# A mixture-of-experts stage in plain float32 products in place of products of high and low parts

## The chip, the core and the metric

The kernel runs on one core of a Trainium2 chip. A core has TensorE (PE for its matmuls, PEld for its weight loads), VectorE (DVE), ScalarE (ACT), GpSimd (POOL) and SyncE (SP), each with a queue of its own that runs in order; they meet only in semaphores. The metric is the device time of one execution in microseconds (us), lower is better.

## The reference, cut to what matters

A transformer block on 16 sequences of 256 tokens, 128 features wide. Its first half is attention with 16 heads of 8 and a relative bias; its second half is a mixture of 8 experts of which each token takes two. Only the experts' products are changed.

```python
x = x + ga * attention(h)                       # 16 x 256 x 128
h = layernorm(x) * (1 + cb) + sb
logits = silu(h @ rw1 + rb1) @ rw2 + rb2        # 8 experts
k_logits, k_index = top_k(logits, 2)
k_prob = softmax(k_logits)
for e in range(8):
    we = sum(where(k_index == e, k_prob, 0.0))
    out += we[:, None] * (silu(xf @ w1[e] + b1[e]) @ w2[e] + b2[e])   # w1[e]: 128 x 512, w2[e]: 512 x 128
x = x + gb * out
```

## The kernel before, in words

**Attention.** A loop over 16 batches (b) of 8 steps (p), with two heads to a step. In each step PE turns exponentials, computes scores and distance products, and works off one entry of a hand-written list of projections (M_SLOTS) and of transposes (X_SLOTS). DVE adds the bias and takes the maximum (L1393), and copies distance products to a stage (L1348); ACT takes exponentials (L750) and copies them back (L761). SP's queue writes the stage to DRAM and reads it back shifted (`write`, `read`). POOL prepares the parts of Q and K (`stack`), normalises, multiplies for the router's silu (`mix`), and scatters finished rows of each token to slots_d in DRAM by expert (`send`).

**The experts' weights, prepared during attention.** Once in each batch SP loads a 128x512 piece of w1 or w2 (`load_piece`, L442), POOL makes from it a high part and a low part in float32r (`split_piece`, L566 and L568), and one batch later SP stores both to pairs_d (`store_piece`, L446). After the last batch SP waits for the last store before it loads anything of the expert stage.

**The expert stage.** The rows of an expert are worked off in 29 jobs of 384 rows (JOBS, ET). A job's inputs are loaded by SP: the rows (`load_x`), and the high and low parts of its expert's two matrices (`load_up`, `load_down`), four jobs deep. A job has 8 parts on PE: `go_up` of four slices k, each three float32r matmuls (high by high, high by low, low by high) into one of two PSUM buffers psH; then `go_down` of the job before, again four slices of three matmuls. Behind `go_up(j, 1)` stands `turn_x(j + 1)` (three transposes), ahead of `go_down(j - 1, 0)` stands `turn_y(j - 2)` (three more). `go_up(j, k)` waits for the silu of slice k - 2. ACT makes of each slice the silu F (`unit`, L820) and its high part FH (`split_f`, L828), and of x the high part xH (L809); DVE makes the low parts FL (L1537) and xL (L1530), adds the second bias (`add_bias`, L1544), and ACT copies the turned result out (`rows_out`, L814). POOL scatters it with three indirect DMAs per job (L652). The first 9 jobs (FULL) are planned from the first 12 batches, so that they start while the last batches' router is still at work: the order of that mixture is written out by hand at the end of each engine's program (`closing`, `closing_extra`, `parts`). PE's and DVE's queues both hold router work and expert work there.

**The end.** SP loads the results back, ACT and DVE weigh and add the two experts of each token, POOL adds the residual, SP stores.

Of the kernel before, what the change touches and what calls it, by code (L numbers as in the profile page):

```python
# [5 lines left out]
B, S, E = 16, 256, 128  # L6
# [118 lines left out]
def program(nc, q, Wq, bq, Wk, bk, Wv, bv, Wo, bo, rel, rw1, rb1, rw2, rb2, w1, b1, w2, b2, c,  # L125
# [3 lines left out]
    with ExitStack() as ctx:  # L129
# [33 lines left out]
        pairs_d = nc.dram_tensor("pairs_d", (EXP, 2, 128, 2, HID), FP, kind="Internal").ap()  # L163
        block = ctx.enter_context(nc.Block(no_gpsimd_drain=True))

        def sm(name):
# [4 lines left out]
                  ahead, rw1_s, rb1T, rw2_s, rb2T, w1, w2, pairs_d, rows, slot_u, earlier, ones,  # L171
# [19 lines left out]
def attention(nc, block, sm, planned, x_v, X, ident, modT, mv, rstd, Wq, bq, Wk, bk, Wv, bv, Wo, bo, rel, c, wmod,  # L191
              ahead, rw1_s, rb1T, rw2_s, rb2T, w1, w2, pairs_d, rows, slot_u, earlier, ones,
# [3 lines left out]
    with ctx:  # L196
# [47 lines left out]
        raw = t("raw", [128, HID])  # L244
        pair = t("pair", [128, 2, HID], FR)
        one = t("one", [128, HID])
# [62 lines left out]
        with ExitStack() as weight_tiles:  # L309
            wUp = weight_tiles.enter_context(nc.sbuf_tensor("wUp", [128, DEEP, 2, HID], FR))  # L310
            wDown = weight_tiles.enter_context(nc.sbuf_tensor("wDown", [128, DEEP, 2, HID], FR))
# [3 lines left out]
        xH = t("xH", [128, 2, ET], FR)  # L315
        xL = t("xL", [128, 2, ET], FR)
        F = t("F", [128, 2, HK, ET])
        yE = t("yE", [128, 2, ET])
        FH = t("FH", [128, 2, HK, ET], FR)
        FL = t("FL", [128, 2, HK, ET], FR)  # L320
# [5 lines left out]
        def pt(name, shape):  # L326
# [32 lines left out]
        raw_in, one_done, pair_high, pair_done, pair_out = (  # L359
            sm("raw_in"), sm("one_done"), sm("pair_high"), sm("pair_done"), sm("pair_out"))  # L360
# [17 lines left out]
        x_turned, x_high, x_low, rows_known = sm("x_turned"), sm("x_high"), sm("x_low"), sm("rows_known")  # L378
        up, silu, high, low, down, y_biased, y_turned, y_rows = (
            sm("up"), sm("silu"), sm("high"), sm("low"), sm("down"), sm("y_biased"), sm("y_turned"),  # L380
            sm("y_rows"))
# [23 lines left out]
        def _(sp):  # L405
# [69 lines left out]
            def load_up(j):  # L475
                e = of_tile(sp, j)
                past(sp, up, HK * (j + 1 - DEEP))
                sp.dma_start(wUp[:, j % DEEP, :, :].bitcast(FP),
                             pairs_d[bass.ds(e, 1), 0].rearrange("a p s h -> p (a s) h")).then_inc(up_in[j % DEEP], 16)

            def load_down(j):
                e = of_tile(sp, j)
                past(sp, down, j + 1 - DEEP)
                sp.dma_start(wDown[:, j % DEEP, :, :].bitcast(FP),
                             pairs_d[bass.ds(e, 1), 1].rearrange("a p s h -> p (a s) h")).then_inc(down_in[j % DEEP], 16)
# [45 lines left out]
        def _(pool):  # L531
# [44 lines left out]
            then(pool.memset(one[:], 1.0))  # L576
# [81 lines left out]
            for b in range(B):  # L658
# [31 lines left out]
                split_piece(b)  # L690
# [24 lines left out]
        def _(act):  # L715
# [108 lines left out]
            def split_f(j, k):  # L824
                act.wait_ge(silu, HK * j + k + 1)
                if k == 0:
                    past(act, down, j - 1)
                act.activation(FH[:, j % 2, k, :], F[:, j % 2, k, :], ACT.Copy).then_inc(high, 1)  # L828

            def weighted_part(c):  # L830
                act.wait_ge(loaded[c], 32)
                if c == 0:
                    act.wait_ge(x_low, JOBS)
# [9 lines left out]
            def part(j, k):  # L843
                if k < HK and j < JOBS:
# [4 lines left out]
                    if k == 1 and j + 1 < JOBS:  # L849
                        split_x(j + 1)  # L850
                    if k > 0:
                        split_f(j, k - 1)
                elif k == HK and j < JOBS:
                    split_f(j, HK - 1)
# [900 lines left out]
```

## Time and profile before

| | |
|---|---|
| time, median of 3 runs | 702.54 us (700.85 to 704.95) |
| the profiled execution's own time | 700.75 us |
| its span, first to last instruction | 699.0 us |
| PE busy, DVE busy, ACT busy, POOL busy | 590.3, 567.4, 574.0, 479.2 us |
| mean granted TensorE clock | 0.958 of full |

The trace is one execution. Its times are from the first instruction; 1.75 us of the profiled execution's own time lie outside the span. A PE record's length includes the time in which its result travels, so that two matmuls in a row overlap in the records, and what a matmul costs in a stream is the distance from its start to the next one's start. A clock of 1.00 is 2.4 GHz, 0.50 is 1.2 GHz.

### The profile page before, as it was taken

The numbers are of one execution on the slowest core, as the hardware profiler recorded it, in microseconds if no ns is written. First come the engines' busy times: TensorE is split into PE (matmuls) and PEld (weight loads), VectorE is DVE, ScalarE is ACT, GpSimd is POOL, SyncE is SP. The second block draws the span as 40 slices with busy tenths as digits, with TensorE's granted clock in tenths as the row PEclk, the third lists the DMA queues.
The fourth block names the chain that finished last, engine by engine and source line by source line (L and its number), as shares of the span: only waits on it lengthen the run. The fifth ranks groups of instructions, "written<-read, shape, count | busy, mean of one in ns | idle before, by whom it ended". The sixth has DMA issues, their size and how long they took to land. (4 is left out here: it accounts for less than half of the span.)

```text
span 699.0 us, 17826 instructions
## 1 busy us (share of the span) xinstructions
PE 590.3 (84%) x4964; PEld 441.5 (63%) x4964; DVE 567.4 (81%) x1974; ACT 574.0 (82%) x1712; POOL 479.2 (69%) x585
## 2 busy tenths in 40 slices
PE   5577798998889889889888988979788999999940
PEld 4444465666656656566665666646577999999840
DVE  6698988988989989989998998997598566666526
ACT  4167899898988989889899898989777789898724
POOL 2771865955879778797787977866366777565645
PEclk9679999999999999999999999999999999999965
DMA  5999788797888888879788888885777998988138
GB/s 143 306 227 306 221 269 269 231 278 236 250 266 241 266 244 259 262 236 276 239 251 277 240 264 244 267 254 155 235 242 242 328 320 275 287 266 272 51 94 267
DMA packets 183286, 172.25 MB, mean 246 GB/s; under 512 B 18115, under 2 KB 167396, under 8 KB 183190
## 3 DMA queue, kind: packets, MB, share of 16 engines
q1 hardware_dynamic: 177926, 162.54, 76.3%
q0 software_dynamic: 4832, 8.44, 3.5%
q8 instruction: 42, 0.69, 0.4%
q14 instruction: 54, 0.44, 0.2%
q10 hardware_dynamic: 432, 0.14, 0.1%
HBM read 97.94 MB, written 74.63 MB: 247 GB/s over the span
## 5 line engine op out<-in xcount | busy, mean ns | idle before, releaser
L750 ACT ACTIVATE P<-NS,nmax 128x256 f32<-128x256 f32 x512 | 254.3, 505 | 42.4 <-DVE nmax L1393 39.5
L1393 DVE CUSTOM_DVE_ANT_0 NS<-psS,bias 128x256 f32<-128x256 f32 x512 | 185.0, 416 | 1.6 <-PE psS L1015 1.3
L1348 DVE COPY stage<-psDist 128x768 f32<-128x768 f32 x125 | 118.0, 944 | 43.0 <-PE psDist L974 13.6
L1033 PE MATMUL psT<-ident,P 128*128 128x128 f32 x1024 | 138.8, 279 | 14.7 <-ACT PT L761 14.6
L1033 PEld LDWEIGHTS psT<-ident,P 128*128 128x128 f32 x1024 | 116.1, 143 | 40.5 <-ACT P L750 22.6
L761 ACT ACTIVATE PT<-psT 128x512 f32<-128x512 f32 x256 | 136.2, 586 | 0.0
L652 POOL DMA_INDIRECT results_d<-y,row_u x87 | 89.1, 1025 | 43.6 <-issue 23.1
L750 ACT ACTIVATION_READ_ACCUMULATOR P<-NS,nmax 128x1 f32 x512 | 100.7, 197 | 0.0
L1015 PE MATMUL psS<-Kst,Qst 32*128 32x256 f32 x512 | 65.2, 333 | 34.8 <-DVE nmax L1393 30.1
L1537 DVE TENSOR_TENSOR FL<-F,FH 128x384 fp32r<-128x384 f32 x116 | 61.5, 554 | 33.3 <-ACT FH L828 33.1
L820 ACT ACTIVATE F<-psS,b1T 128x384 f32<-128x384 f32 x116 | 65.9, 582 | 25.0 <-PE psS L1132 24.9
L644 POOL DMA_INDIRECT slots_d<-rows,slot_u x64 | 64.2, 1003 | 28.8 <-issue 17.3
L1049 PE MATMUL psO<-PT,V 128*32 128x256 f32 x1024 | 79.6, 395 | 0.0
L1015 PEld LDWEIGHTS psS<-Kst,Qst 32*128 32x128 f32 x512 | 38.7, 186 | 60.7 <-DVE nmax L1393 49.1
L952 PE MATMUL psM<-hT,Wqk 128*128 128x256 f32 x244 | 69.0, 406 | 0.5 <-DVE z L1307 0.3
L630 POOL TENSOR_TENSOR th<-z,th 128x512 f32<-128x512 f32 x28 | 35.7, 1276 | 38.0 <-ACT th L776 38.0
L828 ACT ACTIVATE FH<-F 128x384 fp32r<-128x384 f32 x116 | 58.0, 530 | 0.0
L1021 PE MATMUL psDist<-Tst,Qst 32*128 32x192 f32 x488 | 57.6, 314 | 0.0
L952 PEld LDWEIGHTS psM<-hT,Wqk 128*128 128x128 f32 x244 | 42.5, 194 | 22.7 <-DVE xqk L1315 7.5
L553 POOL TENSOR_TENSOR part<-xqk,lowQ 128x512 fp32r<-128x512 f32 x32 | 33.3, 1039 | 21.2 <-DVE xqk L1315 15.3
L1130 PE MATMUL psS<-xH,wUp 128*128 128x384 f32 x116 | 42.8, 369 | 1.8 <-DVE xL L1530 1.4
L555 POOL TENSOR_TENSOR Kst<-xqk,part 128x512 fp32r<-128x512 f32 x32 | 41.2, 1287 | 2.5
(268 smaller groups left out, 1287.7 us busy)
## 6 DMA issues: line engine op xcount, KB each, us to landing
dist_d<-stage SPq DMA_DIRECT2D x128, 384.0 KB, 3.2
bias<-dist_d SPq DMA_DIRECT2D x256, 192.0 KB, 3.3
wUp<-pairs_d SPq DMA_DIRECT2D x29, 512.0 KB, 4.9
wDown<-pairs_d SPq DMA_DIRECT2D x29, 512.0 KB, 4.8
pairs_d<-pair SPq DMA_DIRECT2D x16, 512.0 KB, 4.3
x<-slots_d SPq DMA_DIRECT2D x29, 193.5 KB, 4.1
raw<-in_L_ffn_w_dram SPq DMA_DIRECT2D x16, 256.0 KB, 4.5
y<-results_d SPq DMA_DIRECT2D x16, 256.0 KB, 5.7
```

The costliest lines, as they stand in the source:

```text
L644: pool.indirect_dma_start(out=slots_d, out_offset=bass.IndirectOffsetOnAxis(ap=slot_u[:, j, n:n + 1], axis=0), in_=rows[:, j, r % RINGS, k ...
L652: pool.indirect_dma_start(out=results_d, out_offset=bass.IndirectOffsetOnAxis(ap=row_u[:, j, k:k + 1], axis=0), in_=y[:, j % HELD, k, :], ...
L750: act.activation(P[:, p % 2, h, q, :], NS[:, p % 2, h, q, :], ACT.Exp, scale=-1.0, bias=nmax[:, p % 2, k:k + 1], accum_out=lsum[:, b % 2, ...
L761: act.activation(PT[:, (p // 2) % 2, 2 * (p % 2) + h, :], psT[:, h, :], ACT.Copy)\
L820: act.activation(F[:, j % 2, k, :], psH[:, k % 2, 0:ET], ACT.Silu, bias=b1T[:, bass.ds(e, 1), k:k + 1].rearrange("p a k -> p (a k)"))\
L952: mm = pe.matmul(bank[:, S * n:S * n + S], w[:, 128 * g:128 * g + 128], hT[:], start=True, stop=True)
L1015: mm = pe.matmul(psS[:, h, S * q:S * q + S], Qst[at, b % 2, g, 128 * q:128 * q + 128], Kst[at, b % 2, g, :], start=True, stop=True)
L1033: mm = pe.transpose(psT[:, h, S * k + 128 * q:S * k + 128 * q + 128], P[:, p % 2, h, q, 128 * k:128 * k + 128], ident[:])
L1049: mm = pe.matmul(psO[32 * a:32 * a + 32, 0:S], V[:, par, k, g, a, :, :].rearrange("p c d -> p (c d)"), PT[:, g % 2, a, S * k:S * k + S], s ...
L1348: dve.tensor_copy(stage[:, p % STAGES, :, :, :], bank[:, :, 0:2 * RW].rearrange("p h (q c) -> p h q c", q=2)).then_inc(dist_out, 1)
L1393: dve.tensor_tensor_reduce(NS[:, p % 2, h, q, :], psS[:, h, S * q:S * q + S], bias[:, p, h, q, :], 1.0, 3e38, ALU.add, ALU.min, nmax[:, p ...
L1537: dve.tensor_tensor(FL[:, j % 2, k, :], F[:, j % 2, k, :], FH[:, j % 2, k, :].bitcast(FP), ALU.subtract)\
```

## The change

The experts' products are computed in plain float32: one `matmul` call on float32 tiles in place of three on float32r tiles. All high and low parts go: pairs_d and its preparation (SP's loads and stores, POOL's two operations per batch), ACT's and DVE's parts of x and F. x is copied from PSUM once by DVE (`take_x`). The first matrix is loaded from the input as it is; the second is copied once from w2 to down_d, DRAM to DRAM, in the layout in which it is loaded, in each of the first 8 batches. Left out below are declarations, semaphores and the calls of functions that went.

```diff
-        pairs_d = nc.dram_tensor("pairs_d", (EXP, 2, 128, 2, HID), FP, kind="Internal").ap()
+        down_d = nc.dram_tensor("down_d", (EXP, 128, HID), FP, kind="Internal").ap()
...
-            def load_piece(n):
-                past(sp, pair_done, n)
-                x, k = n // 2, n % 2
-                src = w2[x].rearrange("(k p) e -> p k e", p=128) if k else w1[x].rearrange("p (k e) -> p k e", k=HK)
-                sp.dma_start(raw[:].rearrange("p (k e) -> p k e", k=HK), src).then_inc(raw_in, 16)
-
-            def store_piece(n):
-                sp.wait_ge(pair_done, n + 1)
-                sp.dma_start(pairs_d[n // 2, n % 2], pair[:].bitcast(FP)).then_inc(pair_out, 16)
-
             for b in range(B):
                 for n in range(PAIRS):
-                    if n == 4:
-                        if b > 0:
-                            store_piece(b - 1)
-                        load_piece(b)
+                    if n == 4 and b < EXP:
+                        sp.dma_start(down_d[b].rearrange("p (k e) -> p k e", k=HK),
+                                     w2[b].rearrange("(k p) e -> p k e", p=128)).then_inc(laid_out, 16)
                     write(b, n)
...
             read(B - 1, PAIRS - 1)
-            store_piece(B - 1)
             sp.wait_ge(ahead_in, 16 * len(ahead))
-            sp.wait_ge(pair_out, 16 * B)
+            sp.wait_ge(laid_out, 16 * EXP)
...
-                sp.dma_start(wUp[:, j % DEEP, :, :].bitcast(FP),
-                             pairs_d[bass.ds(e, 1), 0].rearrange("a p s h -> p (a s) h")).then_inc(up_in[j % DEEP], 16)
+                sp.dma_start(wUp[:, j % DEEP, :], w1[bass.ds(e, 1), :, :].rearrange("a p h -> p (a h)"))\
+                    .then_inc(up_in[j % DEEP], 16)
...
-            def split_piece(n):
-                pool.wait_ge(raw_in, 16 * n + 16)
-                past(pool, pair_out, 16 * n)
-                pool.tensor_tensor(pair[:, 0, :], raw[:], one[:], ALU.mult).then_inc(pair_high, 1)
-                pool.wait_ge(pair_high, n + 1)
-                pool.tensor_tensor(pair[:, 1, :], raw[:], pair[:, 0, :].bitcast(FP), ALU.subtract)\
-                    .then_inc(pair_done, 1)
...
-            def split_x(j):
-                act.wait_ge(x_turned, j + 1)
-                past(act, up, HK * (j - 1))
-                act.activation(xH[:, j % 2, :], psX[:, 0:ET], ACT.Copy).then_inc(x_high, 1)
...
                 act.wait_ge(up, HK * j + k + 1)
-                past(act, low, HK * (j - 2) + k + 1)
+                if k == 0:
+                    past(act, down, j - 1)
...
-            def split_f(j, k):
-                act.wait_ge(silu, HK * j + k + 1)
-                if k == 0:
-                    past(act, down, j - 1)
-                act.activation(FH[:, j % 2, k, :], F[:, j % 2, k, :], ACT.Copy).then_inc(high, 1)
...
-                    pe.wait_ge(x_low, j + 1)
+                    pe.wait_ge(x_ready, j + 1)
...
-                pe.matmul(out, wUp[:, j % DEEP, 0, at], xH[:, par, :], start=True, stop=False)
-                pe.matmul(out, wUp[:, j % DEEP, 0, at], xL[:, par, :], start=False, stop=False)
-                pe.matmul(out, wUp[:, j % DEEP, 1, at], xH[:, par, :], start=False, stop=True).then_inc(up, 1)
+                pe.matmul(psH[:, k % 2, 0:ET], wUp[:, j % DEEP, 128 * k:128 * k + 128], xT[:, j % 2, :],
+                          start=True, stop=True).then_inc(up, 1)
...
-                pe.wait_ge(low, HK * j + k + 1)
...
-                pe.matmul(out, wDown[:, j % DEEP, 0, at], FH[:, par, k, :], start=(k == 0), stop=False)
-                pe.matmul(out, wDown[:, j % DEEP, 0, at], FL[:, par, k, :], start=False, stop=False)
-                mm = pe.matmul(out, wDown[:, j % DEEP, 1, at], FH[:, par, k, :], start=False, stop=(k == HK - 1))
+                pe.wait_ge(silu, HK * j + k + 1)
+                mm = pe.matmul(psE[:, 0:ET], wDown[:, j % DEEP, 128 * k:128 * k + 128], F[:, j % 2, k, :],
+                               start=(k == 0), stop=(k == HK - 1))
...
-            def split_x(j):
-                dve.wait_ge(x_high, j + 1)
+            def take_x(j):
+                dve.wait_ge(x_turned, j + 1)
                 past(dve, up, HK * (j - 1))
+                dve.tensor_copy(xT[:, j % 2, :], psX[:, 0:ET]).then_inc(x_ready, 1)
                 dve.tensor_copy(row_u[:, j, :], x[:, j % DEEP, :, E:ROW].rearrange("p k a -> p (k a)"))\
                     .then_inc(rows_known, 1)
-                dve.tensor_tensor(xL[:, j % 2, :], psX[:, 0:ET], xH[:, j % 2, :].bitcast(FP), ALU.subtract)\
-                    .then_inc(x_low, 1)
-
-            def split_f(j, k):
-                dve.wait_ge(high, HK * j + k + 1)
-                if k == 0:
-                    past(dve, down, j - 1)
-                dve.tensor_tensor(FL[:, j % 2, k, :], F[:, j % 2, k, :], FH[:, j % 2, k, :].bitcast(FP), ALU.subtract)\
-                    .then_inc(low, 1)
...
-                if 0 < k <= HK and j < JOBS:
-                    split_f(j, k - 1)
-                    if k == 1 and j + 1 < JOBS:
-                        split_x(j + 1)
+                if k == 1 and j + 1 < JOBS:
+                    take_x(j + 1)
```

## Rows read from the trace of the kernel before

**Rows 1.** Windows: us, then busy us (x records) of PE, PEld, DVE, ACT, POOL; clock; DMA.

```profile
30.00:497.00 467.00, 407.04 (x3876) 275.78 (x3874) 419.68 (x1602) 419.67 (x1367) 341.89 (x431) 0.98 0.83 250
497.00:546.35 49.35, 42.96 (x281) 36.71 (x282) 37.42 (x109) 31.71 (x70) 27.40 (x34) 0.97 0.80 247
546.35:652.12 105.77, 105.77 (x633) 99.81 (x632) 67.44 (x148) 93.68 (x212) 69.57 (x70) 1.00 0.88 288
652.12:667.20 15.08, 11.55 (x68) 10.26 (x66) 7.15 (x15) 8.91 (x20) 10.16 (x11) 1.00 0.04 11
```

**Rows 2.** Waits from 546.35 to 652.12: who waited for whom, us, times, longest.

```profile
DVE FL L1537 <- ACT FH L828: 29.0, 41, 1.3
...
PEld psS L1130 <- ACT F L820: 3.4, 21, 0.2
```

**Rows 3.** Timeline of PE over one job: start us, length us, line, operation.

```profile
561.54 0.49 PE L1110 MATMUL psT<-ident,x 128*128 128x128 f32 x3
561.96 0.44 PE L1130 MATMUL psS<-xH,wUp 128*128 128x384 f32 x1
562.24 0.34 PE L1131 MATMUL psS<-xL,wUp 128*128 128x384 f32 x1
...
563.12 0.49 PE L1119 MATMUL psO<-ident,yE 128*128 128x128 f32 x3
...
566.58 0.49 PE L1110 MATMUL psT<-ident,x 128*128 128x128 f32 x3
```

**Rows 4.** The chain that ended last, from 486 to 560: start us, us.

```profile
504.28 0.88 PE psDist L937 x4
...
551.17 0.17 PE psS L1131
...
551.52 0.33 PE psT L1110 x3
```

**Rows 5.** PE groups of the whole span: xcount, busy us, mean ns, idle.

```profile
L1130 PE MATMUL psS<-xH,wUp 128*128 128x384 f32 x116 | 42.8, 369 | 1.8 <-DVE xL L1530 1.4 <-ACT F L820 0.3 <-issue 0.2
...
L937 PE MATMUL psM<-h2T,rw_s 128*128 128x256 f32 x120 | 33.7, 403 | 0.0
...
L937 PE MATMUL psDist<-h2T,rw_s 128*128 128x256 f32 x8 | 2.1, 379 | 0.0
```

**Rows 6.** Timeline of all engines around one silu, 560.8 to 562.1.

```profile
560.85 0.34 PE L1132 MATMUL psS<-xH,wUp 128*128 128x384 f32 x1
...
561.32 1.10 ACT L820 ACTIVATE F<-psS,b1T 128x384 f32<-128x384 f32 x2 [0.57 <-PE psS L1132]
...
561.95 0.19 PEld L1130 LDWEIGHTS psS<-xH,wUp 128*128 128x128 f32 x1 [0.16 <-ACT F L820]
```

**Rows 7.** Timeline of PE where PE waits.

```profile
541.27 0.55 PE L1119 MATMUL psO<-ident,yE 128*128 128x128 f32 x3 [1.83 <-DVE yE L1544]
...
541.88 0.52 PE L1142 MATMUL psT<-FL,wDown 128*128 128x384 f32 x1
542.20 0.52 PE L1143 MATMUL psT<-FH,wDown 128*128 128x384 f32 x1
...
545.31 0.34 PE L1130 MATMUL psS<-xH,wUp 128*128 128x384 f32 x1
```

**Rows 8.** Timeline of all engines at the stage's end, 660.9 to 672.9.

```profile
662.74 0.55 PE L1119 MATMUL psO<-ident,yE 128*128 128x128 f32 x3 [1.45 <-DVE yE L1544]
...
667.20 0.55 PE L1119 MATMUL psO<-ident,yE 128*128 128x128 f32 x3 [1.83 <-DVE yE L1544]
```

**Rows 9.** Timeline of POOL where its last split ends.

```profile
488.37 1.28 POOL L568 TENSOR_TENSOR pair<-raw,pair 128x512 fp32r<-128x512 f32 x1
...
492.09 1.27 POOL L630 TENSOR_TENSOR th<-z,th 128x512 f32<-128x512 f32 x1 [1.97 <-ACT th L776]
```

**Rows 10.** Waits from 30 to 497.

```profile
POOL th L630 <- ACT th L776: 38.0, 14, 3.3
```

**Rows 11.** POOL's groups from 546.35 to 652.12.

```profile
L652 POOL DMA_INDIRECT results_d<-y,row_u x70 | 71.3, 1018 | 36.5 <-issue 18.5 <-ACT y L814 18.0
```

More of the change, by code:

```diff
@@ L170, in program @@
         attention(nc, block, sm, planned, x_v, X, ident, modT, mv, rstd, Wq, bq, Wk, bk, Wv, bv, Wo, bo, rel, c, wmod,
-                  ahead, rw1_s, rb1T, rw2_s, rb2T, w1, w2, pairs_d, rows, slot_u, earlier, ones,
+                  ahead, rw1_s, rb1T, rw2_s, rb2T, w1, w2, down_d, rows, slot_u, earlier, ones,
                   slots_d, sent, p2, firstrow, expert, fill, filled, b1T, b2T, out_v)
@@ L191, in attention @@
 def attention(nc, block, sm, planned, x_v, X, ident, modT, mv, rstd, Wq, bq, Wk, bk, Wv, bv, Wo, bo, rel, c, wmod,
-              ahead, rw1_s, rb1T, rw2_s, rb2T, w1, w2, pairs_d, rows, slot_u, earlier, ones,
+              ahead, rw1_s, rb1T, rw2_s, rb2T, w1, w2, down_d, rows, slot_u, earlier, ones,
               slots_d, sent, p2, firstrow, expert, fill, filled, b1T, b2T, out_v):
@@ L243, in attention @@
         yT = t("yT", [128, S])
-        raw = t("raw", [128, HID])
-        pair = t("pair", [128, 2, HID], FR)
-        one = t("one", [128, HID])
         stats2 = t("stats2", [128, 2, 6])
@@ L309, in attention @@
         with ExitStack() as weight_tiles:
-            wUp = weight_tiles.enter_context(nc.sbuf_tensor("wUp", [128, DEEP, 2, HID], FR))
-            wDown = weight_tiles.enter_context(nc.sbuf_tensor("wDown", [128, DEEP, 2, HID], FR))
+            wUp = weight_tiles.enter_context(nc.sbuf_tensor("wUp", [128, DEEP, HID], FP))
+            wDown = weight_tiles.enter_context(nc.sbuf_tensor("wDown", [128, DEEP, HID], FP))
         y1 = t("y1", [128, TT, E])
@@ L358, in attention @@
             sm("ctx_done"))
-        raw_in, one_done, pair_high, pair_done, pair_out = (
-            sm("raw_in"), sm("one_done"), sm("pair_high"), sm("pair_done"), sm("pair_out"))
+        laid_out = sm("laid_out")
         m_full, m_dve, m_act, x_full, x_dve, x_act = (
@@ L377, in attention @@
         down_in = [sm(f"down_in{k}") for k in range(DEEP)]
[L378 to L381, printed above, removed]
+        x_turned, x_ready, rows_known = sm("x_turned"), sm("x_ready"), sm("rows_known")
+        up, silu, down, y_biased, y_turned, y_rows = (
+            sm("up"), sm("silu"), sm("down"), sm("y_biased"), sm("y_turned"), sm("y_rows"))
         def of_tile(engine, j):
@@ L483, in load_down @@
                 past(sp, down, j + 1 - DEEP)
-                sp.dma_start(wDown[:, j % DEEP, :, :].bitcast(FP),
-                             pairs_d[bass.ds(e, 1), 1].rearrange("a p s h -> p (a s) h")).then_inc(down_in[j % DEEP], 16)
+                sp.dma_start(wDown[:, j % DEEP, :], down_d[bass.ds(e, 1), :, :].rearrange("a p h -> p (a h)"))\
+                    .then_inc(down_in[j % DEEP], 16)
             sp.wait_ge(planned, 1)
@@ L575, in _ @@
                 pool.memset(tile[:], 0.0).then_inc(pads_zero, 1)
-            then(pool.memset(one[:], 1.0))
             pool.memset(power[:], -0.5)
@@ L832, in weighted_part @@
                 if c == 0:
-                    act.wait_ge(x_low, JOBS)
+                    act.wait_ge(x_ready, JOBS)
                 past(act, summed, c - 1)
@@ L1105, in turn_x @@
                 pe.wait_ge(x_in[j % DEEP], arrivals(j))
-                past(pe, x_high, j)
-                past(pe, x_low, j)
+                past(pe, x_ready, j)
                 past(pe, pt_done, 2 * STEPS if j == 0 else 0)
@@ L1124, in go_up @@
                     pe.wait_ge(up_in[j % DEEP], arrivals(j))
-                    pe.wait_ge(x_low, j + 1)
+                    pe.wait_ge(x_ready, j + 1)
                 past(pe, silu, HK * j + k - 1)
                 past(pe, max_done, 4 * STEPS if (j, k) == (0, 0) else 0)
-                par, at = j % 2, slice(128 * k, 128 * k + 128)
-                out = psH[:, k % 2, 0:ET]
-                pe.matmul(out, wUp[:, j % DEEP, 0, at], xH[:, par, :], start=True, stop=False)
-                pe.matmul(out, wUp[:, j % DEEP, 0, at], xL[:, par, :], start=False, stop=False)
-                pe.matmul(out, wUp[:, j % DEEP, 1, at], xH[:, par, :], start=False, stop=True).then_inc(up, 1)
+                pe.matmul(psH[:, k % 2, 0:ET], wUp[:, j % DEEP, 128 * k:128 * k + 128], xT[:, j % 2, :],
+                          start=True, stop=True).then_inc(up, 1)
             def go_down(j, k):
@@ L1137, in go_down @@
                     past(pe, y_biased, j)
-                pe.wait_ge(low, HK * j + k + 1)
-                par, at = j % 2, slice(128 * k, 128 * k + 128)
-                out = psE[:, 0:ET]
-                pe.matmul(out, wDown[:, j % DEEP, 0, at], FH[:, par, k, :], start=(k == 0), stop=False)
-                pe.matmul(out, wDown[:, j % DEEP, 0, at], FL[:, par, k, :], start=False, stop=False)
-                mm = pe.matmul(out, wDown[:, j % DEEP, 1, at], FH[:, par, k, :], start=False, stop=(k == HK - 1))
+                pe.wait_ge(silu, HK * j + k + 1)
+                mm = pe.matmul(psE[:, 0:ET], wDown[:, j % DEEP, 128 * k:128 * k + 128], F[:, j % 2, k, :],
+                               start=(k == 0), stop=(k == HK - 1))
                 if k == HK - 1:
@@ L1637, in _ @@
             context(B - 1)
-            split_x(0)
+            take_x(0)
             take_closing_extra(1)
```

13 lines of the change are left out of this document (1 added, 12 removed).

## The prediction

> **What bounds the kernel now.** I read the windows by stage first, then the waits and the timeline of PE inside one job, then the chain that ended last. The windows [rows 1] cut the span into attention (to 497), a mixed stage in which the last router work and the first jobs share the queues (497 to 546.35, the start of `turn_x(7)`), the pure expert stage (to 652.12, the start of `turn_x(28)`), and the end of the jobs (to 667.20, the last `turn_y`). In the pure stage PE is busy in all of its 105.77 us; ACT is at 93.68 and DVE at 67.44. A busy PE record can hide a wait, because records overlap, so the timeline has to say it: one job goes from 561.54 to 566.58 [rows 3], and the stage holds 21 such intervals, 105.77 / 21 = 5.04 us each. What PE must do in one: 24 float32r records and 6 transposes. A float32r record of 384 columns is followed by the next after 0.17 to 0.18 (0.1735 over a whole slice), three transposes take 0.33 [rows 4]. 24 x 0.1735 + 0.66 = 4.82. The missing 0.2 us stands behind `turn_x`: from 561.54 to 561.96 instead of 0.33, and 0.28 to the next record instead of 0.17 [rows 3]. That is `go_up(j, 2)` waiting for the silu of slice 0, and the list of waits has it 21 times, 0.16 each [rows 2]. So PE's own streaming is the bound, and DVE's 29.0 us of waits for FH [rows 2] are idle time of an engine that nobody waits for.
>
> **What a plain float32 product costs.** No row has one of 384 columns, but the router's product L937 is plain float32 with 256 columns and a full 128x128 weight. 64 such calls in the program left 120 + 8 = 128 records [rows 5], where L1130 left 116 for 116 float32r calls: a plain product is two records. Four of these records take 0.88 us in the chain [rows 4], 0.22 each, nearly twice what 256 columns of float32r would take at 0.1735 for 384. The step is 0.216 to 0.22; scaled by columns that is 0.324 to 0.33, and I take 0.325, so 0.65 for a product against 3 x 0.1735 = 0.52. From both sides: 0.62 (if part of the 0.22 is a fixed cost of a record) to 0.66. Every product gets about 0.13 us dearer, and there are 29 x 8 = 232.
>
> **The pure stage.** PE's own work becomes 8 x 0.65 + 0.66 = 5.86 us a job. The wait for the silu: before, from the start of the last record of slice 0 (560.85) to the weight load it releases (561.95) pass 1.10 us [rows 6]; the last record is now 0.15 longer, so 1.25. Until the next free slot pass 0.325 (its own), 0.65 (slice 1) and 0.33 (`turn_x`), 1.30, but a weight load of 0.19 us [rows 6] that is to be hidden must start earlier than the slot. It will come some 0.1 late once a job. Slice 3 has the same distances and is pushed back by the first. I take 0.09, with ends 0 and 0.3. A job: 5.95 us, and 21 x 5.95 = 125.0 against 105.8: **+19.2** (ends: 21 x (8 x 0.62 + 0.66) = 118.0, +12.2; 21 x (8 x 0.66 + 0.66 + 0.3) = 131.0, +25.3).
>
> What ACT and DVE lose here (FH, FL, xH, xL: four, four, one and one operation a job; DVE gets one copy of x instead) lies beside PE and is worth nothing but that it cannot lengthen the silu's wait. Nobody waits for a weight DMA in this stage; halving each of them is worth nothing too. POOL's three scatters a job take (71.3 + 18.5) / 70 = 1.28 each [rows 11], 3.85 a job: well below 5.95.
>
> **The mixed stage.** Up to `turn_x(7)` stand 26 up slices and 20 down slices: 46 x 0.13 = +6.0. Against it stand PE's waits: 49.35 - 42.96 = 6.4 us by the windows [rows 1], of which the longest, 1.83, is for yE, which stands in DVE's queue behind low parts and the plan of the last jobs [rows 7]. After this wait PE runs at half clock: records follow each other in 0.32 instead of 0.17, from 541.58 to 545.31 [rows 7], 12 records, 1.6 us lost. A slower PE arrives later at these waits, and DVE and ACT, relieved of the parts, are earlier. The wait ahead of 511.6 for POOL's second normalisation stays; ahead of it 6 products, 0.75, are partly swallowed. Behind it I walked the queues: the arrival at `turn_y(3)` moves from 541.27 to about 541.8 with no wait left, and with no idle PE I expect the half clock to go. So about 4.3 us of waits and 1.6 us of half clock against 6.0: **0**. Ends: +6.0 when nothing is absorbed, 6.0 - 6.4 - 1.6 = -2.0 when all is.
>
> **The end of the jobs.** 6 up and 12 down slices: 18 x 0.13 = 2.3; the wait for the silu shrinks by 0.1. The waits for yE before `turn_y` (1.45 and 1.83 [rows 8]) are a fixed latency behind the last product and stay. **+2.2**. What follows does not change.
>
> **Attention.** POOL loses two operations of 1.28 us a batch, SP one load and one store a batch, and gets a 256 KB copy in eight of them. I give it nothing. POOL waits 38.0 us for ACT's tanh right behind that place [rows 10]. The last split is the instructive one: the chain passes through it, but behind it POOL sits idle for 1.97 us until ACT's th [rows 9], so `mix` starts at 492.09 with or without it. SP's wait for the last store delays only weight loads that no engine waits for. Bounds: 0 to -0.5 us a batch in 14 batches, -7.
>
> **Sum.** 0 + 19.2 + 2.2 = +21.4 on the profiled execution's own 700.75 (span 699.0 and 1.75 outside): 722.15, say 722.2. The median of the runs is 702.54, 1.8 above that execution; I leave the sum unshifted, and the range holds the difference.
>
> **Rivals.** (a) *The plain product is cheap*, the one on the other side. If its two records together cost what one costs in my sum (0.325), PE needs 8 x 0.325 + 0.66 = 3.26 a job, POOL's 3.85 becomes the bound, 21 x (3.85 - 5.04) = -25, the end of the jobs gives 18 x 0.195 = 3.5 more: about 672, a little less with the mixed stage. It decides as soon as a product costs under 0.52. The 0.88 for four records, two products of only 256 columns, speaks against it [rows 4]. The Trainium skill, Perfetto Trace Analysis, Engine Utilization, states that TensorE's output rate is halved for its FP32 low-high kind; read as the rate of the whole product that is this rival, and the trace speaks against that reading. Its page FP8 and Floating Point Precision, TensorE Precision Notes, speaks against the change instead: true FP32 takes four passes; by an estimate from that a product is 4 x 384 / 2.4 GHz = 640 ns, and a job would be 0.08 shorter than in my sum. 3 in 100. (b) *Attention profits* from a lighter POOL and lighter DMA queues (DMA share 0.83 there [rows 1]): 0.5 us in 14 batches, about 715. Against it: nobody is seen waiting for POOL or for these DMAs in the steady batches. 7 in 100. (c) *The mixed stage absorbs nothing*, since its waits are for chains that begin on PE itself and move with it: +6.0, 728. 15 in 100. (d) *The silu's wait grows* to 0.3 a job because both slices wait and no weight load is hidden: +4.4, 726.6. 12 in 100. My forecast: 63 in 100.
>
> The range 716 to 729 leaves out (a), most of (b) and the corners. About 0.5% is what a measurement of this kernel can tell from no change. Slower 0.96, within it 0.01, faster 0.03.
>
> **What would show it.** Two records for each product, 0.32 to 0.33 apart; intervals between `turn_x` of 5.9 to 6.0; PE without idle time and ACT under 60% in the pure stage; the batches of attention as long as before; no half clock ahead of the pure stage. I am wrong if the product is not near 0.65, or if attention's batches change.

## Result and the profile after

The changed kernel takes 719.09 us (median of 9 runs, 717.7 to 722.23) against 703.17 (10 runs, 700.85 to 704.95): ratio 1.0236, 95% interval 1.0215 to 1.0258. It is slower, by 16 to 17 us. Its profiled execution took 722.99, above all nine, its span is 721.3.

Its windows by the same stages as in [rows 1] (columns as there; first batch's end to the last batch's end, mixed, pure, end of the jobs):

```profile
70.97:498.49 427.52, 381.81 (x3660) 260.03 (x3656) 384.85 (x1448) 391.55 (x1279) 285.81 (x376) 0.98 0.75 225
498.49:550.01 51.52, 47.35 (x252) 29.45 (x252) 27.99 (x86) 23.46 (x44) 27.76 (x41) 1.00 0.55 165
550.01:673.64 123.63, 123.63 (x464) 74.49 (x463) 29.79 (x64) 56.98 (x107) 69.61 (x71) 1.00 0.52 156
673.64:690.37 16.73, 13.70 (x50) 7.58 (x48) 3.08 (x7) 5.56 (x11) 9.17 (x11) 1.00 0.03 7
```

The 21 jobs of the pure stage take 123.63 instead of 105.77, and PE is busy in all of it, as it was before. ACT is down from 93.7 to 57.0, DVE from 67.4 to 29.8, the DMA share from 0.88 to 0.52: everything that the change relieved was beside the bound. The mixed stage ran at full clock (1.00), where before it had 0.97.

One job in the timeline of PE, after (start us, length us):

```profile
567.76 0.49 PE L1062 MATMUL psT<-ident,x 128*128 128x128 f32 x3
568.09 1.52 PE L1080 MATMUL psS<-xT,wUp 128*128 128x384 f32 x4
569.45 0.49 PE L1071 MATMUL psO<-ident,yE 128*128 128x128 f32 x3
569.77 2.75 PE L1088 MATMUL psT<-F,wDown 128*128 128x384 f32 x8
572.36 1.45 PE L1080 MATMUL psS<-xT,wUp 128*128 128x384 f32 x4
573.65 0.38 PE L1062 MATMUL psT<-ident,x 128*128 128x128 f32 x2
```

The first record of the product behind `turn_x` alone, and its weight load:

```profile
568.05 0.19 PEld L1080 LDWEIGHTS psS<-xT,wUp 128*128 128x128 f32 x1
568.09 0.55 PE L1080 MATMUL psS<-xT,wUp 128*128 128x384 f32 x1
```

A group's start to the next group's start is what counts. Three transposes: 569.77 - 569.45 = 0.32. Eight records of L1088, the four products of `go_down`: 572.36 - 569.77 = 2.59, 0.324 each. Four of L1080: 1.29, 0.3225 each. The first four, behind `turn_x`, take 569.45 - 568.09 = 1.36, 0.07 more. By the starts of the single records the 0.07 lies between the first and the second of them (0.39 instead of 0.32, in all 21 jobs). The first one's weight load starts at 568.05, 0.05 behind the end of the silu of slice 0 (568.00), and only 0.04 ahead of its product: I read the 0.07 as the silu's wait. A job goes from 567.76 to 573.65, 5.89. The waits of the stage, and ACT and PEld around one of them, after:

```profile
DVE yE L1482 <- PE psT L1088: 88.5, 21, 4.5
ACT F L786 <- PE psS L1080: 66.6, 43, 2.6
...
PEld psS L1080 <- ACT F L786: 7.3, 21, 0.4
```

```profile
567.42 1.23 ACT L786 ACTIVATE F<-psS,b1T 128x384 f32<-128x384 f32 x2 [2.59 <-PE psS L1080]
...
568.70 0.30 PEld L1080 LDWEIGHTS psS<-xT,wUp 128*128 128x128 f32 x2 [0.35 <-ACT F L786]
```

The list gives PEld 7.3 us of waiting for the silu, 0.35 a job, where before it was 3.4 [rows 2]. This is another place than that of the 0.07: PEld waits for the silu of slice 1, ahead of the next product, and PE loses nothing by it, since that product still starts 0.32 behind the record before it. Each record has a weight load of its own (463 loads to 464 records), so a product has two where before it had three, and PEld has idle time to spend (74.5 us busy of 123.6). The waits of DVE and ACT for PE are what the relief looks like.

**Where the 16 us come from.** I compared several executions by stage. A stage is cut at the same instructions in each: the ends of batches at the start of DVE's reciprocal of the row sums, the expert stages at the starts of `turn_x(7)`, of `turn_x(28)` and of the last transpose of the last `turn_y` (0.2 to 0.3 later than in the windows), then the rest of the span. All are profiled executions, us:

| | span | batch 0 | 1 to 3 | 4 to 13 | 14, 15 | mixed | pure | end | rest |
|---|---|---|---|---|---|---|---|---|---|
| before, first | 699.0 | 66.98 | 84.33 | 290.00 | 52.76 | 52.29 | 105.77 | 15.36 | 31.52 |
| e5_before | 697.6 | 67.28 | 85.15 | 290.10 | 52.76 | 50.73 | 105.62 | 15.36 | 30.60 |
| e12_before_look | 703.4 | 71.11 | 84.45 | 290.25 | 53.78 | 52.24 | 105.63 | 15.36 | 30.58 |
| after, first | 721.3 | 70.97 | 84.47 | 289.61 | 53.44 | 51.52 | 123.63 | 16.95 | 30.71 |
| e1_after | 718.0 | 71.12 | 83.96 | 289.49 | 51.81 | 51.51 | 123.63 | 16.93 | 29.55 |
| e2_prep | 721.7 | 71.36 | 84.45 | 290.03 | 54.21 | 51.51 | 123.63 | 16.95 | 29.57 |
| e3_late | 718.5 | 70.72 | 84.56 | 289.54 | 51.82 | 51.51 | 123.63 | 16.95 | 29.76 |
| e4_parts | 721.2 | 67.41 | 85.73 | 289.63 | 53.43 | 54.32 | 123.74 | 16.94 | 30.00 |
| e6_three | 691.7 | 66.86 | 84.34 | 290.12 | 52.77 | 47.15 | 105.62 | 14.96 | 29.88 |
| e8_filled | 720.0 | 72.41 | 84.69 | 289.45 | 51.80 | 51.51 | 123.62 | 16.94 | 29.57 |
| e10_before_filled | 701.8 | 71.93 | 84.59 | 290.02 | 52.76 | 50.71 | 105.62 | 15.37 | 30.80 |

The pure stage repeats to 0.2 us whatever else is done, and holds 18.0 of the difference. The two first profiles differ in batch 0 by 4.0 us too, which the steps of the change give no reason for; the experiments had to look into both.

### The profile page after: what moved, and what is told of

Same layout as the page of the kernel before. It is cut to its first block and busy times, and to the rows that moved or that the text cites. A ratio compares the mean times of both kernels' runs of the same rounds, so it can differ in the third digit from the quotient of the medians.

```text
span 721.3 us, 16867 instructions
## 1 busy us (share of the span) xinstructions
PE 616.6 (85%) x4732; PEld 409.0 (57%) x4732; DVE 516.5 (72%) x1858; ACT 522.8 (72%) x1567; POOL 433.6 (60%) x552
## 5 line engine op out<-in xcount | busy, mean ns | idle before, releaser
L986 PE MATMUL psT<-ident,P 128*128 128x128 f32 x1024 | 141.3, 282 | 12.8 <-ACT PT L731 12.7
L986 PEld LDWEIGHTS psT<-ident,P 128*128 128x128 f32 x1024 | 119.0, 145 | 37.8 <-ACT P L720 20.5
L623 POOL DMA_INDIRECT results_d<-y,row_u x87 | 85.6, 984 | 64.4 <-ACT y L779 44.4
L1482 DVE TENSOR_SCALAR yE<-psT,b2T 128x384 f32<-128x384 f32 x29 | 17.9, 618 | 110.4 <-PE psT L1088 101.9
L1080 PE MATMUL psS<-xT,wUp 128*128 128x384 f32 x232 | 86.3, 494 | 0.8 <-ACT F L786 0.7
L1088 PE MATMUL psT<-F,wDown 128*128 128x384 f32 x232 | 80.1, 487 | 0.0
L1080 PEld LDWEIGHTS psS<-xT,wUp 128*128 128x128 f32 x232 | 39.3, 189 | 27.3 <-ACT F L786 9.8
L1088 PEld LDWEIGHTS psT<-F,wDown 128*128 128x128 f32 x232 | 41.7, 190 | 22.5
```

Of the source, the lines that this page charges most:

```text
L623: pool.indirect_dma_start(out=results_d, out_offset=bass.IndirectOffsetOnAxis(ap=row_u[:, j, k:k + 1], axis=0), in_=y[:, j % HELD, k, :], ...
L986: mm = pe.transpose(psT[:, h, S * k + 128 * q:S * k + 128 * q + 128], P[:, p % 2, h, q, 128 * k:128 * k + 128], ident[:])
L1080: pe.matmul(psH[:, k % 2, 0:ET], wUp[:, j % DEEP, 128 * k:128 * k + 128], xT[:, j % 2, :], start=True, stop=True).then_inc(up, 1)
L1088: mm = pe.matmul(psE[:, 0:ET], wDown[:, j % DEEP, 128 * k:128 * k + 128], F[:, j % 2, k, :], start=(k == 0), stop=(k == HK - 1))
```

## The experiments

**Both kernels again: e1_after, e5_before.** No edit.

> The changed kernel once more, for a second profile and a paired ratio. My theory: all of the loss is PE's dearer product in the expert stage, so the distance of two jobs stays at 5.88 us and the pure stage at 21 x 5.88 = 123.6; what differs between executions of the same kernel lies in the first batch of attention (its end was at 67.0 in the profile of before and at 71.0 in that of after). I expect the end of the first batch to move by up to 4 us between profiles of this same kernel, the rest to repeat within 1 us, and a ratio of 1.022 to 1.026. Rival: the first batch is 4 us later because of the change (the copy of w2 is issued there); then it ends at 71 again.

> The kernel before once more, for a second profile. Attention's first batch ended at 67.0 in the first profile of before and at 70.7 to 71.4 in four profiles of kernels with plain products, at 67.4 in the fifth. If its length is a property of the execution, I expect it at 67 or 71 here, whichever; if the change lengthens it, at 67 again. All other stages as in the first profile: batches 28.9 to 29.2, mixed stage 52 (with a half clock of 3.4 us), pure stage 105.8, end of the jobs 15.4.

e1_after: 719.88, ratio 1.0243 (1.0213 to 1.0272). e5_before: 702.54, ratio 0.9989 (0.9967 to 1.0011). The profile of e1_after ended batch 0 at 71 again, as its rival has it, and that of e5_before at 67 again, so this pair left the 4 us open. In e5_before the mixed stage had no half clock, against what I expected. The spread of one kernel's runs is 4 to 6 us, and the profiles' stages above show what it is made of: half-clock stretches that come in some executions, in batches 14 and 15 and in the mixed stage (some 1.6 us each), and batch 0.

**The product alone: e2_prep against e6_three.** e2_prep is the changed kernel with the preparation of the weights' parts put back (loads, POOL's two operations, stores), the products plain. e6_three has the same program, but three float32r passes of the same operands for each product (in `go_down` as in `go_up` below) and loads the high parts of the weights from pairs_d, so that its products come out three times too large and hold nothing of low parts:

```diff
-                pe.matmul(psH[:, k % 2, 0:ET], wUp[:, j % DEEP, 128 * k:128 * k + 128], xT[:, j % 2, :],
-                          start=True, stop=True).then_inc(up, 1)
+                for n in range(3):
+                    mm = pe.matmul(psH[:, k % 2, 0:ET], wUp[:, j % DEEP, 128 * k:128 * k + 128], xT[:, j % 2, :],
+                                   start=(n == 0), stop=(n == 2))
+                mm.then_inc(up, 1)
```

> The changed kernel, with the preparation of the parts kept although nobody uses it: in each batch SP loads a piece and stores a pair, POOL makes the two parts, and SP waits for the last store. Outputs are unchanged. Theory: worth nothing beside the attention (batches of 28.9 to 29.05 as before, POOL idle in front of mix): time within 0.3% of the changed kernel. Rival: attention profits from its absence by up to 0.5 us a batch, then this one is 5 to 8 us slower than the changed kernel; a smaller rival: only the first batch, where the DMA share is 0.97 and more, profits, then 1 to 3 us slower.

> As e2_prep (plain float32's structure, preparation kept), but every product is three float32r matmuls of the same operands again: x, F and the high part of the weights, added three times. This changes the computation (each product comes out three times as large, and without its low parts); ACT and DVE make no parts. So it differs from e2_prep in the price of a product alone. Theory: a product costs 0.52 instead of 0.645, PE needs 4.82 and 0.2 of waiting for the silu, 5.03 a job: pure stage 105.8 as before, 17.9 less than e2_prep; end of the jobs 1.6 less; mixed stage 46 to 50 because neither the dear products nor the parts are in it. Together 21 to 25 us below e2_prep and 1 to 6 below the kernel before. Rival: the records' price depends on something else of the new stage (weights' layout, fewer DMAs, ACT); then a job is not back at 5.03.

e2_prep: 722.89, ratio 1.0271 (1.0242 to 1.0301). e6_three: 697.44, ratio 0.9927 (0.99 to 0.9953). The preparation costs e2_prep 3.0 us against e1_after by the medians, more than the 0.3% of my theory, though the intervals of the two ratios overlap. Windows of the mixed and the pure stage, e2_prep and then e6_three:

```profile
500.05:551.56 51.51, 47.35 (x252) 29.46 (x252) 27.91 (x86) 23.43 (x44) 27.72 (x41) 1.00 0.60 171
551.56:675.19 123.63, 123.63 (x465) 74.54 (x464) 29.74 (x64) 56.90 (x107) 69.56 (x71) 1.00 0.55 156
```

```profile
494.09:541.24 47.15, 42.47 (x297) 36.16 (x298) 27.64 (x85) 22.65 (x44) 25.83 (x39) 1.00 0.59 177
541.24:646.86 105.62, 105.62 (x632) 99.80 (x631) 26.99 (x64) 54.59 (x107) 70.58 (x73) 1.00 0.63 187
```

With DVE and ACT relieved alike, the plain product costs 18.0 in the pure stage, 4.4 in the mixed one and 2.0 in the end: 24.4, where the medians are 25.5 apart and the ratios, each to runs of the kernel before beside it, some 24. And e6_three's pure stage is that of e5_before to the hundredth, 105.62, with DVE at 27 in place of 67: the parts of x and F cost nothing there. Without them, and with half of each weight load, the mixed stage is 3.6 shorter (50.73 to 47.15) and the end 0.4.

**The parts alone: e4_parts.** The changed kernel with ACT's and DVE's high and low parts computed again and waited for as before, though no product reads them.

> The changed kernel, with ACT's and DVE's high and low parts of x and F made as before and waited for by PE, though its plain products don't read them. Outputs are unchanged. Theory: in the pure stage PE stays the bound, 5.88 to 6.05 a job (the silu may come later behind the parts, up to 0.2 more), and the mixed stage becomes 2 to 5 us longer, because DVE's queue holds router work behind parts again: 3 to 8 us slower than the changed kernel, near 1.03 of the kernel before. Rival: the relief of ACT and DVE is worth nothing anywhere, time as the changed kernel.

719.9, ratio 1.0253 (1.0225 to 1.028). Its windows, mixed and pure:

```profile
496.20:550.52 54.32, 48.06 (x252) 29.20 (x253) 41.02 (x117) 35.09 (x75) 30.46 (x41) 1.00 0.58 167
550.52:674.26 123.74, 123.74 (x465) 74.50 (x464) 75.21 (x168) 94.94 (x212) 68.41 (x69) 1.00 0.54 152
```

DVE gets 45 us more to do in the pure stage and ACT 38, and the stage is 0.1 longer. The mixed stage is 2.8 longer: there both queues also hold router work that PE waits for. The median does not show it: 719.9 against e1_after's 719.88, so the 3 to 8 us slower that I expected did not come. In its profile batch 0 is 3.7 shorter than in e1_after, which would hide the 2.8 if most of its executions were like this one; one profile does not tell. The 0.4 of the end are not the parts' work: e4_parts has them and ends like the changed kernel (16.94). They stand in the wait for yE ahead of the last `turn_y`, 1.83 before [rows 8] and 1.45 or 1.46 in the changed kernel, e4_parts and e6_three; why stays open.

**The preparation: e2_prep against e1_after, e3_late.** e3_late makes the copy of w2 in batches 4 to 11 in place of 0 to 7.

> The changed kernel, with the eight copies of w2 in batches 4 to 11 in place of 0 to 7. Theory: no difference, within 0.3%, and the first batch ends as early or late as before. Rival: the copy in batch 0 stands in the queues ahead of the bias transfers while the DMA engines are saturated (share 0.97 from 20 to 50 us); then the first batch ends 2 to 4 us earlier and so does the kernel.

720.15, ratio 1.0236 (1.0209 to 1.0263), with batch 0 at 71 again: where the copy lies is indifferent. The preparation shows in the table by columns: batches 4 to 13 take 290.0 to 290.3 in the six executions listed that have it and 289.5 to 289.6 in the five that don't, 0.05 a batch. In the last two batches it costs another 0.8 to 1.0 (52.76 against 51.8 undisturbed, 54.2 against 53.4 with a half-clock stretch).

**The 4 us of the first batch: e8_filled, e10_before_filled, e12_before_look.** So far all plain kernels without parts had ended batch 0 at 71, all others at 67, which looked like the change. The edit of the first two, into the changed kernel and into the one before, where PE is otherwise idle for 4.3 us:

```diff
+            for n in range(40):
+                pe.transpose(psT[:, 0, 0:128], ident[:], ident[:])
             pe.wait_ge(dist_out, AHEAD)
```

> The changed kernel plus 40 dummy transposes of 128 columns on PE, at a place where PE otherwise waits 4.3 us for DVE in the first batch (about 24.5 to 29). They do no work of the reference. In the kernels that ended their first batch at 71 the records of PE between 38 and 41.5 run at half clock, in those that ended it at 67 at full clock. Theory 1: the 4 us are the granted clock of that stretch, so PE kept busy ahead of it keeps the clock up: the first batch ends at 67 or earlier, everything behind it is unchanged (pure stage 123.6), median 714 to 716. Theory 2: the 4 us come from what the change took away or put into the queues: the first batch still ends at 71, median 719 to 720. If the dummies themselves are in the way, the first batch ends at 72 or later.

> The kernel before plus the same 40 dummy transposes. Theory 1 (the first batch hangs on the granted clock alone, not on the change): the first batch ends at the same time as in the filled changed kernel, within 0.5 us, and the filled pair differs by the product alone, 17.9 in the pure stage and 1.6 in the end, less 0 to 3 in the mixed stage, so by 17 to 19.5. Theory 2: the two filled kernels still stand 4 us apart in the first batch, and 21 or more apart in all.

> The kernel before once more, for its trace alone. Its two profiled executions so far ended the first batch at 67, with the dummies in it at 72, and both were 2 to 4 us faster than its median. Theory 1: the first batch has two outcomes in the same program, 67 and 71, that hang on the granted clock at the start: here it may be either. Theory 2: each program has its own: 67 again.

e8_filled: 721.53, ratio 1.0265 (1.0234 to 1.0297). e10_before_filled: 705.22, ratio 1.0027 (1.0007 to 1.0047). My cure fell, and the 714 to 716 with it: batch 0 ends at 72.4 and 71.9. The dummies began at half clock themselves (the first 15 or so 0.213 us apart in e10_before_filled, the rest 0.109), and the low stretch moved instead of going. PE in e10_before_filled:

```profile
25.07 6.20 PE L1076 MATMUL psT<-ident 128*128 128x128 f32 x40
...
39.18 2.08 PE L952 MATMUL psM<-hT,Wqk 128*128 128x256 f32 x4
```

But most of the question is answered: with the filler both kernels end batch 0 within 0.5 us of each other, and their medians stand 16.3 apart, as the originals do. And the kernel before, unedited, took 705.18 with batch 0 at 71.11 in e12_before_look. So the same program has both outcomes, and the change isn't needed for the longer one. Whether it makes it more frequent is not shown: none of the four profiles of plain kernels without parts or dummies has the 67, and one of three of the kernel before has the 71. On the other side e2_prep and e6_three, which differ in the expert stage alone, have 71 and 67, and e9_single_lean below, with no plain product, has 70.8. The same place in two executions of one program, PE of e12_before_look and then of the first profile of before:

```profile
38.03 1.92 PE L952 MATMUL psM<-hT,Wqk 128*128 128x256 f32 x4
39.74 1.91 PE L1033 MATMUL psT<-ident,P 128*128 128x128 f32 x8
```

```profile
38.02 1.13 PE L952 MATMUL psM<-hT,Wqk 128*128 128x256 f32 x4
39.06 1.11 PE L1033 MATMUL psT<-ident,P 128*128 128x128 f32 x8
```

Both start within 0.01 us; in the first the same records take 1.7 times as long, mostly at half clock, and DVE's copy of the distances comes 1.2 us later. What decides between the two stays open. In the first profile of before the eight transposes ahead of this place ran at half clock (1.91 us) and PE was idle for 0.96, in e12_before_look at nearly full clock (1.18) and for 1.71; but e5_before had them at full clock (1.04) and 2.33 idle, and stayed at full clock. What that then meets, DVE and POOL in e12_before_look:

```profile
42.19 0.96 DVE L1348 COPY stage<-psDist 128x768 f32<-128x768 f32 x1 [1.23 <-PE psDist L1021]
...
43.90 0.54 DVE L1367 SCALAR_TENSOR_TENSOR modT<-modT,gabo 128x16 f32<-128x16 f32 x1
44.47 0.17 DVE L1364 TENSOR_SCALAR gabo<-modT 128x16 f32<-128x16 f32 x1
44.68 0.47 DVE L1365 TENSOR_SCALAR gabo<-gabo 128x16 f32<-128x16 f32 x1
45.18 0.96 DVE L1366 TENSOR_TENSOR modT<-modT,gabo 128x16 f32<-128x16 f32 x1
46.18 0.17 DVE L1367 SCALAR_TENSOR_TENSOR modT<-modT,gabo 128x16 f32<-128x16 f32 x1
46.39 1.12 DVE L1370 TENSOR_SCALAR gabo<-modT,bo 128x16 f32<-128x16 f32 x1
47.42 0.41 DVE L1393 CUSTOM_DVE_ANT_0 NS<-psS,bias 128x256 f32<-128x256 f32 x1
```

```profile
43.79 0.61 POOL L560 TENSOR_TENSOR nrm<-X,mv 128x256 f32<-128x256 f32 x1
44.48 0.63 POOL L561 TENSOR_TENSOR nrm<-nrm,rstd 128x256 f32<-128x256 f32 x1
45.08 1.03 POOL L553 TENSOR_TENSOR part<-xqk,lowK 128x512 fp32r<-128x512 f32 x1
46.19 1.29 POOL L555 TENSOR_TENSOR Kst<-xqk,part 128x512 fp32r<-128x512 f32 x1
```

and the same operations of DVE in the first profile of before:

```profile
40.98 0.96 DVE L1348 COPY stage<-psDist 128x768 f32<-128x768 f32 x1
...
42.68 0.17 DVE L1367 SCALAR_TENSOR_TENSOR modT<-modT,gabo 128x16 f32<-128x16 f32 x1
...
43.77 0.65 DVE L1370 TENSOR_SCALAR gabo<-modT,bo 128x16 f32<-128x16 f32 x1
44.34 0.41 DVE L1393 CUSTOM_DVE_ANT_0 NS<-psS,bias 128x256 f32<-128x256 f32 x1
```

Operations of 16 columns that take 0.17 us alone take 0.47 to 1.12, and each long one ends within 0.04 us of the end of a POOL operation (44.44 and 44.40, 45.15 and 45.11, 46.14 and 46.11, 47.51 and 47.48). The long ones began while a POOL operation was running; the two of 0.17 between them began 0.01 ahead of POOL's next. POOL's are within 0.04 us of the same places in both executions; DVE's have slid into them. 1.2 us of PE's clock have become 3.1 when the maxima start (44.34 against 47.42), and 4.1 at the end of the batch.

**What bounds a cheaper product: e7_single, e11_two, e9_single_lean.** One and two float32r passes per product, high parts of the weights and the rounded x and F alone. e7_single leaves the two correction products out, e11_two adds the same product twice, so that it comes out twice too large. e9_single_lean halves the preparation (one operation of POOL, a store of 256 KB, no copy of w2); by my oversight it was built on the kernel of two passes, not of one as its expectation says, so its products are those of e11_two, which is its partner, and a single pass with the smaller preparation was not run.

> As e6_three, but one float32r matmul for each product: high part of the weights by rounded x and F. This changes the computation: the experts' products lose their low parts. Theory: PE needs 8 x 0.1735 + 0.66 = 2.05 a job and is no bound any more; the next one is POOL's three scatters at 1.28 each, 3.85 a job: pure stage 81, so 43 below the changed kernel, the end of the jobs 4 to 6 below, the mixed stage 3 to 8 below: 664 to 672 in all. Rival: the round trip of the silu (1.1 us for each two slices) binds instead; then a job is at 2.8 plus what ACT adds, and POOL still holds it at 3.85 or above. If a job is well under 3.85, my price of the scatter is wrong.

> Two float32r passes for each product, the same operands in both, so the products come out twice too large; high parts of the weights only, no low parts. Preparation kept in full. PE's work in a job is 16 x 0.1735 + 0.66 = 3.44 us, more than the 2.05 of a single pass but still under POOL's three scatters, 3.85. Theory 1: POOL bounds both, so a second pass costs nothing from the jobs on: median 680 to 683, and up to 2 more if the end of the jobs shows it. Theory 2: PE still sets the time where jobs are fed unevenly, and each pass costs its share: a third of the way from three passes' 697.4 is gained for each, so about 689 (PE's slice of 1.39 us a job over 21 jobs would be 29 us between one and two passes if PE were the bound, which the 16.6 us between three passes and one already exclude).

> One float32r pass for each product as before, now with a preparation of its own size: POOL rounds the piece once (one operation of 1.28 us in place of two), SP stores 256 KB in place of 512 KB, no copy of w2, no low part anywhere. Leaves out the two correction products of the kernel before, so its products have float32r precision. Theory 1: preparation is hidden in every steady batch (batches 4 to 13 took 289.5 to 290.1 in every kernel so far), so the median stays at that of the single pass with full preparation, 680.8, within 1.5. Theory 2: POOL and the DMA queues are what the steady batches share, so half the preparation gives 0.3 to 0.5 us a batch, 674 to 677. The jobs are bound by POOL's three scatters of 1.28 us, 3.85 a job, in either case.

e7_single: 680.82, ratio 0.9672 (0.964 to 0.9704). e11_two: 678.18, ratio 0.9661 (0.9634 to 0.9688). e9_single_lean: 679.36, ratio 0.9662 (0.9625 to 0.9699). From three passes to two 19 us, from two to one nothing: POOL's queue of scatters is the bound. POOL in the middle and at its last scatter, and then PE, in e11_two:

```profile
583.82 0.98 POOL L653 DMA_INDIRECT results_d<-y,row_u  x1 [0.30 <-issue]
585.11 0.98 POOL L653 DMA_INDIRECT results_d<-y,row_u  x1 [0.31 <-ACT y L810]
586.40 0.98 POOL L653 DMA_INDIRECT results_d<-y,row_u  x1 [0.30 <-issue]
...
648.24 0.98 POOL L653 DMA_INDIRECT results_d<-y,row_u  x1 [0.30 <-issue]
```

```profile
582.02 0.49 PE L1093 MATMUL psT<-ident,x 128*128 128x128 f32 x3
...
585.95 0.49 PE L1093 MATMUL psT<-ident,x 128*128 128x128 f32 x3
```

A scatter follows the last after 1.29, three make 3.87, and a job of PE takes 3.93. All 87 scatters follow each other like this, from 537.43 to 648.24 in e11_two and from 541.43 to 652.29 in e7_single: 110.8 and 110.9 us. With one pass PE runs ahead (75 us in the pure stage, 84 with two) and then the rest of the span is 53 us long, with two passes 40: PE's lead ends in the same backlog of scatters. That is what my 664 to 672 for e7_single left out. The price of a scatter was right, but I took 3.85 for the job of the pure stage (it was 3.57) and let the rest of the span stay at 30 us. On the way PE waits for rows, in e7_single from 560 to 600, and comes back at half clock:

```profile
PE psT L1093 <- DMA x<-slots_d: 9.3, 8, 2.8
```

```profile
586.27 0.90 PE L1093 MATMUL psT<-ident,x 128*128 128x128 f32 x3 [2.77 <-DMA x<-slots_d]
...
588.10 1.63 PE L1122 MATMUL psT<-F,wDown 128*128 128x384 f32 x4
```

Four float32r records at 588.10 take 1.43 to the next group, 0.36 each. Leaving out half of the preparation is worth nothing that can be measured in the time (679.36 and 678.18). The version that beats both kernels, if its products may have the precision of float32r, is e7_single.

## Why the prediction was right, by its steps

The direction, the place and the size hold: 722.2 predicted, 719.09 measured, inside 716 to 729. Of the difference of the medians, 16 to 17, the sum of +21.4 is 4 to 5 too large. By pairs of profiles with the same form of batch 0 (e12_before_look to the first profile after, 17.9; e10_before_filled to e8_filled, 18.2):

| term | predicted | first pair | filled pair |
|---|---|---|---|
| batch 0 | 0 | -0.1 | +0.5 |
| batches 1 to 15 | 0 (to -7) | -1.0 | -1.4 |
| mixed stage | 0 | -0.7 | +0.8 |
| pure stage | +19.2 | +18.0 | +18.0 |
| end of the jobs | +2.2 | +1.6 | +1.6 |
| rest | 0 | +0.1 | -1.2 |

The medians are closer together still; the profile of e10_before_filled is the fastest of its 12 runs, 1.7 below their median, and has no half-clock stretch in the last two batches or the mixed stage.

- **Product: 0.645, predicted 0.65.** Two records, 0.3225 apart, as scaled from the router's 256 columns [rows 4]. The Trainium skill, FP8 and Floating Point Precision, TensorE Precision Notes, counts four passes; the estimate from it, 640 ns, agrees with 0.645. The rate that the Trainium skill, Perfetto Trace Analysis, Engine Utilization, gives for FP32 low-high would, read as the rate of the whole product, make an estimated 320 ns of it. The measured 0.645 speaks against that reading; 0.3225 is one of a product's two records.
- **The silu's wait: 0.07, predicted 0.09.** With the product this makes 16 x 0.3225 + 0.65 + 0.07 = 5.88 in place of 5.95. These two, times 21, are the 1.2 us that the pure stage is below the sum. Rival (d), 0.3, did not come, although PEld does wait 0.35 a job: that wait costs PE nothing.
- **Pure stage, what is relieved is worth nothing: right.** e6_three and e4_parts show it from both sides, at 105.62 and 123.7.
- **Mixed stage: the sum right, by another split.** I had 6.0 against 4.3 absorbed and 1.6 of half clock. The product costs 4.4 there (46 slices at the measured 0.1245 are 5.7, so 1.3 absorbed), the relief of DVE and ACT gives 2.8 to 3.6 back, and 1.5 more when the execution before had its half-clock stretch (52.29 and 52.24; without it 50.73 and 50.71). The stretch was no property of the kernel before, as I took it: two of its four profiles have it, and e5_before ran on at full clock behind the same wait for yE (1.81 us). The five profiles of plain kernels without parts have 51.5 and none of it.
- **End: +1.6, predicted +2.2.** The product costs 2.0, and 0.4 comes back in the last wait for yE, which I took as fixed: 1.46 in place of 1.83. It is not the parts' absence that gives it (e4_parts has 1.45), and what does stays open.
- **Attention: nothing, nearly right.** It gives 0.5 in ten steady batches and about 1 in the last two. Rival (b), 0.5 in each of 14 batches, is excluded.
- **The rest** is about 1 us shorter in most executions after (29.6 against 30.6 to 30.8). Why stays open; e2_prep and e6_three, with the preparation, have 29.6 and 29.9, so it is not that.
- **Rival (a)'s 672**, the time if a product were cheap, was too low by the reckoning that failed in e7_single: at 0.35 a product e11_two took 678, since the scatters still owed at the end of the jobs count too.
- **The base.** I set the sum on the profiled execution's 700.75 and said the median was 1.8 higher. With more runs the median of before is 702.7 to 703.6, and that profile was one of its luckier executions, by the first batch. That this takes back half of what the sum had too much is chance.

The first two profiles alone would have misled: they differ by 22.2, which fits +21.4 best of all, and 4.0 of it is batch 0. Both filled kernels have the long form and their medians stand 16.3 apart, so its share in the medians is likely small. That is argued: how often each program takes which form was not measured.

## What to carry to other kernels

Price a new product form per product in PE time, from any row of the same form, before counting what it takes off the other engines: here 74 us of DVE's and ACT's work in the pure stage and two fifths of the DMA share left with PE still the bound, and 0.12 us on each of 232 products decided. Where one engine's time is cut in steps, look up the next bound first; here dropping one pass of three was worth 19 us and dropping the next nothing, because POOL's scatters stand at 3.87 a job. And profile a kernel twice before explaining a difference of a few us that sits far from the edit: the same program gave 67 and 71 for the same batch.

## What was not expected of the hardware

- Operations of DVE that take 0.17 us alone lasted until a POOL operation that had begun before them ended, up to 1.12 us, while two that began 0.01 ahead of one took 0.17. The Trainium skill, SBUF — State Buffer, "SBUF: two separate sides", has a shared port pair that is an exclusive lock: whichever starts first, a GpSimd operation or one of DVE in a 2-port mode or with two SBUF inputs, holds it for the whole instruction. The order of the starts and the common ends agree with it. The ends come only 0.03 to 0.04 behind POOL's, less than the 0.17 of an operation that waited to begin, and the trace does not show which mode DVE's were in. No run here took POOL's operation away, so this reading is argued, not shown.
- The same group of PE, started within 0.01 us of the same time in two executions of one program, ran mostly at half clock in one and at full clock in the other, and 1.2 us of PE's time had grown to 4.1 at the end of the batch.
- Dummy transposes on an idle PE did not keep the clock up: 40 of them took 6.20 us from 25.07 on, where 40 at 0.109 would be 4.4, and the low stretch came later, at 39.18. But the clock rose while PE ran nothing but them: after 3.3 us of transposes 0.213 apart in e10_before_filled, after some 5.4 us in e8_filled, they follow each other after 0.109.
